# Second layer: the normalise of the mixed rows on ScalarE, with moments of its own

**Profiler page.** How to read it: one execution, slowest core, us unless ns; L and a number is a source line. 1 busy time by engine, 2 the same in 40 slices (tenths; PEclk the granted TensorE clock), 3 DMA queues, 4 the chain that set the end, 5 groups by cost and what they waited for, 6 DMA issues and landing times.

```text
span 948.1 us, 20540 instructions
## 1 busy us (share of the span) xinstructions
PE 845.4 (89%) x7905; PEld 547.3 (58%) x7905; DVE 751.6 (79%) x1078; ACT 258.5 (27%) x469; POOL 242.1 (26%) x298
## 2 busy tenths in 40 slices
PE   5779999999999999999999896999999469999996
PEld 1455666566566556646556663777777355555552
DVE  5688888888988888888888756488884268888873
ACT  1121212112112121211212111445444224544451
POOL 2011011111111111111110124355662234444421
PEclk9799999999999999999999997999999869999999
DMA  6021011101101110110100033455553333323210
GB/s 234 1 67 68 14 55 66 55 11 66 66 0 66 66 45 21 66 33 0 33 22 1 12 129 95 155 162 160 169 160 133 119 91 88 109 89 100 89 44 34
DMA packets 32079, 71.04 MB, mean 75 GB/s; under 512 B 6128, under 2 KB 6256, under 8 KB 31792
## 3 DMA queue, kind: packets, MB, share of 16 engines
q1 hardware_dynamic: 25424, 49.88, 15.0%
q0 software_dynamic: 6320, 20.71, 7.7%
q10 hardware_dynamic: 304, 0.01, 0.0%
HBM read 49.88 MB, written 20.71 MB: 74 GB/s over the span
## 4 chain that ended last, share of the span: by engine, by line
PE 62%; DVE 23%; issue 6%; POOL 4%; ACT 2%; DMA 1%; DVEq 1%; POOLq 0%; ACTq 0%
PE ps L1148 57%; PE ps L1152 5%; DVE w_exp L786 4%; DVE w_exp L756 4%; DVE stats L717 3%; DVE X L1052 2%; POOL rstd L413 2%; POOL veps L410 2%; DVE X L796 1%; DVE X L792 1%; DVE work L734 1%; ACT w_exp L689 1%; DVE w_exp L1103 1%; DVE w_exp L1113 1%; DVE w_exp L1109 1%
## 5 line engine op out<-in xcount | busy, mean ns | idle before, releaser
L1148 PE MATMUL ps<-w_exp,work 128*32 128x256 f32 (+1 forms) x1494 | 204.5, 408 | 9.0 <-DVE w_exp L756 8.2
L786 DVE TENSOR_TENSOR w_exp<-ps,work 128x1024 f32<-128x1024 f32 x128 | 152.9, 1218 | 31.7 <-PE ps L1148 31.6
L1148 PE MATMUL ps<-w_exp,w_att 64*64 64x256 f32 (+1 forms) x2080 | 144.2, 391 | 11.4 <-ACT w_exp L689 11.4
L756 DVE TENSOR_TENSOR w_exp<-work 128x1024 f32<-128x1024 f32 (+1 forms) x96 | 146.5, 1569 | 5.2 <-ACT work L549 5.2
L1148 PEld LDWEIGHTS ps<-w_exp,work 128*32 128x32 f32 (+1 forms) x1494 | 112.9, 136 | 61.0 <-DVE w_exp L756 34.8
L1148 PEld LDWEIGHTS ps<-work,w_shared 128*128 128x128 f32 x1024 | 118.9, 195 | 12.7 <-issue 12.7
L1148 PE MATMUL ps<-work,w_shared 128*128 128x128 f32 x1024 | 125.1, 281 | 0.0
L1148 PE MATMUL ps<-work 32*128 32x256 f32 (+1 forms) x1152 | 91.8, 392 | 28.3 <-DVE w_exp L786 24.0
L410 POOL TENSOR_SCALAR veps<-mv 128x1 f32<-128x1 f32 x64 | 26.1, 407 | 353.0 <-DVE mv L722 353.0
L1148 PEld LDWEIGHTS ps<-w_exp,w_att 64*64 64x64 f32 (+1 forms) x2080 | 78.0, 135 | 59.1 <-issue 21.9
L1148 PEld LDWEIGHTS ps<-work 32*128 32x128 f32 (+1 forms) x1152 | 63.8, 188 | 72.1 <-issue 67.8
(11 more groups left out here) (147 smaller groups left out, 994.4 us busy)
## 6 DMA issues: line engine op xcount, KB each, us to landing
y_slots<-work SPq DMA_DIRECT2D x47, 256.0 KB, 2.3
ctx_t<-in_ctx SPq DMA_DIRECT2D x32, 256.0 KB, 2.6
w_exp<-in_w_gu SPq DMA_DIRECT2D x16, 512.0 KB, 3.7
X<-in_x SPq DMA_DIRECT2D x16, 256.0 KB, 4.0
w_exp<-in_w_dn SPq DMA_DIRECT2D x16, 256.0 KB, 4.2
x_rows<-work SPq DMA_DIRECT2D x16, 256.0 KB, 2.0
out<-w_exp SPq DMA_DIRECT2D x16, 256.0 KB, 2.0
w_shared<-in_w_sgu SPq DMA_DIRECT2D x1, 2048.0 KB, 9.1
```

The lines of the kernel that those rows point to most:

```text
L756: dve.tensor_tensor(zr[slot][:, at * T:(at + nw) * T].rearrange("p (w t) -> p w t", w=nw), q.unsqueeze(1).broadcast_to([P, nw, T]), window ...
L786: dve.tensor_tensor(half_slot(n).rearrange("p (w c t) -> p c w t", w=GW, c=4), ps[:, bank:bank + 2, :].rearrange("p b (h w t) -> p (b h) w ...
L1148: return pe.matmul(out, lhsT, rhs, start=start, stop=stop, **kw)
```

**Old kernel.**

| | before |
|---|---|
| median of 3 runs | 949.95 us (949.25 to 952.53) |
| the profiled execution's own time | 949.86 us |
| its span in the trace | 948.1 us |
| VectorE busy, whole span | 751.6 us (79%) |
| ScalarE busy, whole span | 258.5 us (27%) |
| TensorE matmuls busy, whole span | 845.4 us (89%) |
| 730 to 948 us: TensorE / VectorE / ScalarE / GpSimd busy | 178.02 / 153.31 / 88.56 / 78.88 us |
| 730 to 948 us: granted clock of TensorE | 0.93 |

**Reference program.**

```python
x = x + jnp.tanh(g_ffn[0]) * _L0_ffn_ref(_layernorm(x, axis=-1), ...)      # experts' halves are added: the "mix"
x = x + jnp.tanh(g_xattn[1]) * _L1_xattn_ref(_layernorm(x, axis=-1), ctx_4096, ctx_4096, ...)
x = x + jnp.tanh(g_ffn[1]) * _L1_ffn_ref(_layernorm(x, axis=-1), ...)

def _layernorm(x, axis=-1, eps=1e-05):
    m = jnp.mean(x, axis=axis, keepdims=True)
    v = jnp.var(x, axis=axis, keepdims=True)
    return (x - m) / jnp.sqrt(v + eps)
```

**Change tried.** The mixed rows' normalise of the second layer goes from VectorE to ScalarE, as x times scale plus shift in one activation. Statistics of the mixed rows go to a tile of their own, `moments`, and GpSimd makes a third number, the shift, for it. VectorE waits for the normalise of the tile before at the head of the next mix. The residual's normalise stays on VectorE.

```diff
@@ -92,6 +92,7 @@
         veps = sb("veps", [P, 1])
         held = sb("held", [P, 1])
         rstd = sb("rstd", [P, 1])
+        moments = sb("moments", [P, 5])
         ctx_t = sb("ctx_t", [P, T])
         xn = sb("xn", [P, T])
         xo = sb("xo", [P, T])
@@ -222,7 +223,7 @@
 
         S = {}
         for name in """zeroed small_loaded layer1_loaded shared_loaded iota_done ident_done gates_done gbias_done x_loaded ctx_loaded
-                experts_loaded stats_ready veps_ready rstd_ready a_normed b_normed normed
+                experts_loaded stats_ready veps_ready rstd_ready mix_stats_ready veps3_ready scale3_ready mix_shift_ready a_normed b_normed normed
                 late_loaded
                 heads_done heads_turned spread_ready q_projected k_projected v_projected q_copied k_copied v_copied
                 qk_done d_done diff_read exp_done p_ready bc_done av_read w_done r_read xo2_ready x1_done
@@ -504,6 +505,20 @@
                                             in_offset=bass.IndirectOffsetOnAxis(ap=slot_of[:, i, k:k + 1], axis=0)
                                             ).then_inc(S_(f"rows{u}{k}_gathered"), 16)
 
+            def root_shift():
+
+                m = moments[:, :]
+                pool.wait_ge(s.mix_stats_ready, 1)
+                pool.sem_clear(s.mix_stats_ready)
+                pool.tensor_scalar(m[:, 2:3], m[:, 1:2], EPS, None, ALU.add).then_inc(s.veps3_ready, 1)
+                pool.wait_ge(s.veps3_ready, 1)
+                pool.sem_clear(s.veps3_ready)
+                pool.tensor_tensor(m[:, 3:4], m[:, 2:3], consts[:, 0:1], ALU.pow).then_inc(s.scale3_ready, 1)
+                pool.wait_ge(s.scale3_ready, 1)
+                pool.sem_clear(s.scale3_ready)
+                pool.tensor_scalar(m[:, 4:5], m[:, 0:1], m[:, 3:4], -1.0, ALU.mult, ALU.mult
+                                   ).then_inc(s.mix_shift_ready, 1)
+
             def add_bias(i):
                 pool.wait_ge(s.normed, i + 1)
                 pool.tensor_tensor(X[:, bass.ds(i, 1), :], X[:, bass.ds(i, 1), :], bias_ffn.unsqueeze(1),
@@ -511,7 +526,7 @@
 
             def turn3(i):
                 if follows(i, 2):
-                    root()
+                    root_shift()
                 if follows(i, 4):
                     gather(i + 4)
                 if later(i):
@@ -678,6 +693,18 @@
                 sc.wait_ge(s.xf_turned, i + 1)
                 sc.activation(xfT, ps[:, 5, :], ACT.Copy).then_inc(s.xfT_ready, 1)
 
+            def row_tile(i):
+                return X[:, bass.ds(i, 1), :].squeeze(1)
+
+            def normalise_mix(i):
+
+                sc.wait_ge(s.mix_shift_ready, 1)
+                sc.sem_clear(s.mix_shift_ready)
+                if later(i):
+                    sc.wait_ge(s.q3_done, i)
+                sc.activation(xn[:, :], row_tile(i), ACT.Identity, bias=moments[:, 4:5],
+                              scale=moments[:, 3:4]).then_inc(s.xn_ready, 1)
+
             def turn3(i):
                 if later(i, 2):
                     copy_xf(i - 2)
@@ -685,6 +712,8 @@
                 sc.activation(pr, pr, ACT.Exp, scale=LH ** -0.5).then_inc(s.e3_done, 1)
                 sc.wait_ge(s.pT_done, i + 1)
                 sc.activation(prT, ps[:, 6, :], ACT.Copy).then_inc(s.prT_ready, 1)
+                if follows(i, 2):
+                    normalise_mix(i + 2)
                 sc.wait_ge(s.av_done, i + 1)
                 sc.activation(xh.rearrange("p (j f t) -> p f j t", f=2, t=LH),
                               ps[:, 0:2, 0:4 * LH].rearrange("p f (j t) -> p f j t", t=LH), ACT.Copy).then_inc(s.xh_ready, 1)
@@ -701,10 +730,13 @@
             for k in range(4):
                 sc.wait_ge(s.wl_turned, k + 1)
                 sc.activation(wlT[:, k, :], ps[:, WL_BANKS[k], :], ACT.Copy).then_inc(s.wlT_ready, 1)
+            normalise_mix(0)
+            normalise_mix(1)
             turn3(0)
             turn3(1)
-            with sc.Fori(2, TILES - 1) as i:
+            with sc.Fori(2, TILES - 2) as i:
                 turn3(i)
+            turn3(TILES - 2)
             turn3(TILES - 1)
             copy_xf(TILES - 2)
             copy_xf(TILES - 1)
@@ -1043,23 +1075,25 @@
             dve.wait_ge(s.const3_loaded, 16 * 5)
             dve.tensor_scalar(bias_ffn, bias_ffn, gates[:, 3:4], None, ALU.mult).then_inc(s.gated_bias, 1)
 
+            def row_statistics(i):
+                part_statistics(row_tile(i))
+                dve.wait_ge(s.halves_ready, 1)
+                dve.sem_clear(s.halves_ready)
+                dve.bn_aggr(moments[:, 0:2], stats[:, :]).then_inc(s.mix_stats_ready, 1)
+
             def mix(i, n, u):
                 for k in range(2):
                     if k:
                         dve.wait_ge(s.half_mixed, 1)
                         dve.sem_clear(s.half_mixed)
+                    elif later(i):
+                        dve.wait_ge(s.xn_ready, i)
                     dve.wait_ge(S_(f"rows{u}{k}_gathered"), 16 * (n + 1))
                     dve.scalar_tensor_tensor(X[:, bass.ds(i, 1), :], yg[:, bass.ds(i, 1), k, :], comb[:, k, bass.ds(i, 1)],
                                              X[:, bass.ds(i, 1), :], ALU.mult, ALU.add).then_inc(s.half_mixed, 1)
                 dve.wait_ge(s.half_mixed, 1)
                 dve.sem_clear(s.half_mixed)
-                statistics(row_tile(i))
-
-            def finish_mix(i):
-                root_in()
-                if later(i):
-                    dve.wait_ge(s.q3_done, i)
-                normalise(row_tile(i), xn[:, :], s.xn_ready)
+                row_statistics(i)
 
             def copy_qk(i, m):
 
@@ -1111,8 +1145,6 @@
                 dve.reciprocal(r3, s3).then_inc(s.d_link, 1)
                 dve.wait_ge(s.d_link, 3 * i + 3)
                 dve.tensor_tensor(d3v, d3v, per_head(r3), ALU.mult).then_inc(s.p3_ready, 1)
-                if follows(i, 2):
-                    finish_mix(i + 2)
                 if later(i):
                     residual3(i - 1)
                 if follows(i, 1):
@@ -1124,11 +1156,9 @@
                     finish_residual3(i - 1)
 
             mix(0, 0, 0)
-            finish_mix(0)
             mix(1, 0, 1)
             for m in range(2):
                 copy_qk(0, m)
-            finish_mix(1)
             turn3(0, 0, 2)
             turn3(1, 0, 3)
             with dve.Fori(0, TILES // 4 - 1) as n:
```

**Outcome.** The kernel needs nearly the same time, 0.28% more.

The changed kernel takes 952.23 us (median of 20 runs, 950.52 to 954.62) against 949.76 us for the kernel before (20 runs, 947.24 to 952.53). The ratio is 1.0028, 95% interval 1.0017 to 1.0038: slower by about 2.5 us. The profiled execution of the changed kernel took 950.98 us, its span 948.4 us.

The account below looks back on a forecast made before the run. The prediction took a 10.59 us loop per turn through VectorE, TensorE and two ScalarE copies as the bound. 949.95 us plus 0.5 for ScalarE's delays plus 0.5 at the start gave about 951, predicted as 950.9 us, range 948.0 to 954.0.

Parts of the forecast that it names:

- no change as the likeliest case: Whole kernel: time stays about as before; chance 0.65, against 0.12 for faster and 0.23 for slower.
- ScalarE's waits: Second layer's turns: waits around ScalarE's added normalise delay its copy 0 to 0.1 us per turn, 0.5 us over fourteen.
- The 0.54 us taken from VectorE lie beside the loop and turn into idle time: Each second-layer turn: normalise leaves VectorE's stretch beside TensorE, so 0.54 us becomes idle time before the maximum.
- The strongest way to a faster time: Turns without idle time: VectorE's round is the true limit, 0.25 us per turn returns, giving 946.5 us; faster had chance 0.12.
- The normalise fits into ScalarE's gap: Between ScalarE's two copies in a turn: 0.92 us free, normalise takes 0.78 us, leaving 0.14 us for waits.
- GpSimd has time for the third number in the steady turns: GpSimd in steady turns: the third number costs 0.23 us plus a handover, and there is time for it.
- The start: Ahead of the second layer's first turn: third number and slower normalise, with nothing to hide them, add some 0.5 us once.

**Why the prediction was right on the outcome and wrong on the terms.**

The forecast was 950.9 us in a range of 948.0 to 954.0, with no change as the likeliest case: 0.5 us of cost at the start and 0.5 us in the turns. Measured were 952.23 us, 1.0028 times the kernel before (1.0017 to 1.0038): inside the range, but clear of noise and slower, by 2.5 us where 1 us was forecast. That some cost in the turns was forecast is luck: it was put at ScalarE's waits, which cost nothing, and the cost that came was not in the sum.

**The main cause.** The third number that ScalarE's normalise needs delays GpSimd's two indirect gathers, and in its new place the second of them holds up a handover from TensorE to ScalarE on the loop that sets the turn: it now starts 0.17 us after the last weighted-values matmul, where before it started 0.78 us ahead of that matmul. The copy of the weighted values starts 1.60 us after the copy of the turned probabilities in the changed kernel and 1.52 us after it before; the turn is 10.67 us and not 10.59 us. Ten such turns cost 0.8 to 0.9 us. Without the third number, with the gathers behind the residual's rstd, or with the gathers 0.29 us later, the copies were 1.51 to 1.52 us apart and the turn 10.59 us. The changed kernel's own last turns, with the third number and without gathers, were 10.58 and 10.59 us too. With the third number alone put into the kernel before, with the normalise still on VectorE, the turn was 10.67 to 10.70 us in most turns. The other part is the start of the layer, 0.95 us once; with the first two tiles' normalise back on VectorE it was gone from the trace. Start and ten turns make 1.7 us, and all runs compared at equal clock give 1.7 ± 0.4 us; the rest of the 2.5 us between the medians is not accounted for by the edit.

**The 0.54 us taken from VectorE lie beside the loop and turn into idle time: right.** With the gathers moved behind, VectorE idled 0.71 us ahead of most maxima, released by TensorE, and the turn stayed at 10.59 us. The strongest way to a faster time, that VectorE's round was the limit in the turns without idle time, fell with that. Its ground was also misread: the prediction took two maxima, one with 0.26 us of idle time and one with none, for turns that alternate, but in the trace of before 11 of the 12 maxima from the fourth to the fifteenth have 0.25 or 0.26 us, and the one without is the exception.

**The normalise fits into ScalarE's gap: right.** 0.78 us was priced from the nearest activation, 0.805 us was measured, and ScalarE was idle for 0.22 to 0.30 us behind it. The delay of 0 to 0.1 us a turn that was forecast for its waits, 0.5 us in all, did not come: with the normalise on ScalarE and the gathers moved behind, ten turns took 105.89 us against 105.88 before.

**GpSimd has time for the third number in the steady turns: this step failed, in its price and in its consequence.** I priced it at 0.23 us plus a handover, from another 128x1 instruction. It took 0.82 us, plus 0.20 us of handover. In the first three tiles of the layer it took 0.27 us. From the fourth on it starts just before VectorE's addition of two SBUF tiles (0.68 us) and ends 0.05 us after it; that addition stands there because the normalise ahead of it has gone. The Trainium skill, GPSIMD Engine Reference, section "Specifications", says that GpSimd's SBUF interfaces are shared with VectorE, with contention when VectorE has two SBUF inputs. This instruction agrees, 0.82 against 0.27 us. GpSimd's power is less clear: it started 0.25 us ahead of a VectorE multiplication that also reads two SBUF tiles and kept its 0.57 us, and took 1.08 us in the one turn, of the kernel with the third number alone, in which it started 0.04 us behind that multiplication. The cause of the 0.82 us was not isolated by a run.

I then asked only whether GpSimd would be late for its own consumers. It was, by 0.35 to 0.71 us for the residual's normalise, and that by itself cost nothing, as the run with the shorter row shows below. Nothing in the prediction asked what the gathers behind it would meet in their new place, and the whole cost of the turns lies there.

**The start: right in kind, half the size.** 0.5 us was forecast, 0.95 us measured. The normalise of the first tile is handed to TensorE at 757.47 us, 5.77 us after the first mixed half, against 5.04 us before: third number with handovers, and 0.81 us on ScalarE for 0.55 us on VectorE. The rest, 0.22 us, I put down to VectorE, which starts its next mix only behind that normalise (5.75 us after the first mixed half, 4.90 us before); no run isolates it. With the third number left out the start is 0.31 us longer than before and not 0.95.

**A reading of the profile that misled.** In the changed kernel the residual's normalise has 0.35 to 0.71 us of idle time ahead of it, put down to GpSimd's rstd, and VectorE goes from it into the maximum without a break. The chain of waits therefore passes through GpSimd: third number, gathers, rstd. My first theory was that chain. But with GpSimd's row 0.45 us shorter (the addition of eps ahead of the residual's rstd left out) and the gathers in place, the turn was still 10.67 us and VectorE merely idled 0.44 us at another spot. Two chains had the same length to within about 0.1 us, and the profile names one.

What stays open: by which path a gather delays the handover, whether in the semaphore, at ScalarE, through the transfers it starts or in TensorE's real end, which the trace models. The two kernels with turns of 10.59 us and ScalarE's normalise complete differ at equal clock (0.3 ± 0.5 us with the gathers last, 0.9 ± 0.6 us with the gathers 0.29 us later) though both have 0.8 us of start, so the split between start and turns is known from whole runs to about half a microsecond; the finer figures rest on one trace of each kernel.

**What to carry to other kernels.**

Work taken from an engine beside the loop that sets the turn was worth nothing here, however busy that engine was (VectorE: 79% of the whole span), and what such a move needs in exchange must be priced with its new neighbours: ask for every small instruction not only who waits for it, but what stands behind it in its queue and what that will then coincide with. When a chain of waits and a measured loop are equal in length, shorten one without moving anything else, and move it without changing its length; a run that does both at once settles neither. Where one turn changes by less than 1%, compare turn by turn between the same two points: a span of one execution can hide it behind the clock.

**What the runs showed of the hardware.**

An indirect gather on GpSimd makes a handover from TensorE to ScalarE late by 0.07 to 0.11 us when it falls at certain moments of the gather, although neither engine touches the gather's data. From the records of single instructions, last weighted-values matmul to the start of ScalarE's copy, at full clock: 0.285 us in all steady turns of the kernel before, of the one without the third number, and of the two with the gathers moved; 0.36 to 0.40 us in turns where a gather started 0.15 to 0.18 us after that matmul or about 0.31 us before it; 0.285 us again where one started 0.10 to 0.12 or 0.78 us before it. So not the presence of a gather but its phase counts. VectorE and ScalarE are not what differs: in the changed kernel and in the one with the gathers moved behind, their instructions around the handover start at the same distances from that matmul to within 0.01 us (ScalarE's normalise 0.74 us before it in both), and only GpSimd's stand elsewhere.

The mean granted clock of an execution, 0.960 to 0.969 in all runs here, moved the span of every kernel: by 6.1 us per 0.01 over all of them, by 5.2 to 7.0 us within single ones. In the profile of before TensorE idled from 750 to 757 us, and its granted clock was 0.50, the lower of its two levels (1.2 GHz), from 750 to 765 us and again from 770 to 775 us. In the changed kernel it was 1.00 in the second of these stretches, and the second maximum came 10.36 us after the first and not 12.15 us. Part of that was lost again: its clock was 0.50 from 780 to 785 us, where before had 0.82, and the next turn took 12.32 us and not 11.74. From the first maximum to the fourth it took 33.36 us, against 34.48 us before, and these 1.1 us hid most of the change in its profile. The Trainium skill, TensorE: Matmul & The Clock Gate, section "What's actually happening", says that this gate follows the engine's recent activity and that the cost of a warm-up varies from run to run. This case agrees: the granted clock was low behind the idle stretch, and over 54 runs of the kernel before its mean was 0.960 to 0.969.
